# A GNN edge stage: the gathered half of the sum moves from TensorE's accumulation to VectorE

## The chip, the cores and the metric

The kernel runs on one core of a Trainium2 chip. The metric is the device time of one execution in microseconds; lower is better. Of the core's engines, TensorE (PE) multiplies matrices, VectorE (DVE) and ScalarE (ACT) work elementwise, GpSimd (POOL) here issues gathers, and SyncE (SP) issues DMAs.

## What is computed

Four graph layers run one after another over 6,250 nodes with 64 features and 200,000 edges (`src`, `dst`); `dst` is sorted. After each layer comes `x = layernorm(x + layer(x))`. The first three aggregate over edges with a dense adjacency. The change touches the fourth only, which works on each edge by itself:

```python
pair = concat(x[src], x[dst])                 # [edges, 128]
h = relu(pair @ W1 + b1)                      # [edges, 64]
interaction = h @ W2 + b2
gated = interaction * sigmoid(interaction @ Wg + bg)
pooled = segment_sum(gated, src) / max(count(src), 1)
```

`pair @ W1` is split ahead of the stage: with W1 = [Wa; Wb] it is `(x @ Wa)[src] + (x @ Wb)[dst]`, two tables with a row per node. The stage sums one row of each per edge.

## The kernel before

Everything ahead of about 2,138 us (sorting the edges by `src`, the adjacency, three layers, the two tables) stays as it is. Then comes the edge stage, the loops at the end of each engine's program.

**Items and groups.** The sorted edges are cut into groups of 512 (G = 4 blocks of P = 128): 391, padded to GR = 392. An item is one group seen from one tile of 128 source nodes; a group that crosses a tile's border is worked on twice, so there are ITEMS = 440. Every engine loops over the items four at a time (`Fori(1, ITEMS // 4)`), behind a prefix that is written out, and each waits for semaphores of the others.

**The five engines for item i:**
- POOL (`gather_group`, L1071) gathers the `dst` rows of a group from the table in HBM into one of RING = 8 slots of BGT, by four indirect DMAs (L1089). Before group g it waits until ACT has copied the group eight earlier out of its slot (L1080 reads the item number, L1081 waits on `b_copied`).
- SP (`load_ids`, L1216) broadcasts the 512 source numbers to all partitions (SROW, four slots).
- DVE makes two one-hot tables: OT (`make_hot_t`, L913: nodes on partitions, 512 edges on columns, bf16) and OS (`make_hot`, L921: edges on partitions, nodes on columns, four instructions). It multiplies interaction and gate (`gated`, L930) and adds the item's sum to its tile's total (`add_sum`, L938).
- ACT takes the item's source rows and its gathered rows to AT and BT (`copy_part`, L1378: L1382 and L1387, four slots each), does the ReLU (`hidden`, L1390) and the sigmoid (`gate`, L1396). Its order is hidden(i), copy_part(i + 2), gate(i - 1).
- PE does three steps, in the order hidden(i), interact(i - 1), sum_edges(i - 2). `hidden` (L1714) fills one bank with h before the ReLU, features on partitions and 512 edges on columns: three bf16 products of AT (the exact sum of three bf16 parts is the f32 row) with OT (L1723), and four f32 products with the identity that add the gathered rows turned round (L1726). `interact` (L1730) multiplies by W2 and by W2 Wg; `sum_edges` (L1740) sums by source node with OS as weights.

An f32 product stands in the trace as two matmuls and two weight loads, a transpose as one of each.

Of the kernel before, what the change touches and what calls it, by code (L numbers as in the profile page):

```python
# [15 lines left out]
P = 128  # L16
NODES = 6250
EDGES = 200000
D = 64
# [64 lines left out]
G = 4  # L84
GROUPS = -(-EDGES // (P * G))
ITEMS = GROUPS + NT - 1
# [51 lines left out]
def build_gnn(nc, x_in, src_in, dst_in, w0, b0, u1, v1, w2l, b2l, w1, b1, w2, b2, wg, bg, out):  # L138
# [11 lines left out]
    with ExitStack() as ctx:  # L150
# [151 lines left out]
        BT = ring(4, G * D, F32)  # L302
        AT = ring(4, 3 * D, BF16)
# [94 lines left out]
        ot_ready = sem("ot_ready")  # L398
        os_ready = sem("os_ready")
        h_ps_ready = sem("h_ps_ready")  # L400
        h_ready = sem("h_ready")
        g_ps_ready = sem("g_ps_ready")
        gate_ready = sem("gate_ready")
# [46 lines left out]
        def _(e):  # L450
# [462 lines left out]
            def make_hot_t(i, rnd, s, first):  # L913

                e.wait_ge(srow_landed[s], 16 * rnd + 16)
                if not first:
                    e.wait_ge(h_ps_ready, i - 1)
                e.tensor_scalar(OT[:, s % 2, :], SROW[:, s, :], part_f[:, 0:1], None,
                                ALU.is_equal).then_inc(ot_ready, 1)

            def make_hot(i, s, first):  # L921

# [22 lines left out]

            e.wait_ge(total_zeroed, 1)
            e.sem_inc(sum_taken, 1)
            for i in range(4):
                make_hot_t(i, 0, i, i < 2)
                if i >= 2:  # L950
                    gated(i - 2, i % 2, i < 4)
                if i >= 3:
                    add_sum(i - 3, (i - 3) % 2)
                make_hot(i, i, True)
            with e.Fori(1, ITEMS // 4) as r:
# [6 lines left out]
            for i in (ITEMS - 2, ITEMS - 1):  # L962
                gated(i, i % 2, False)
            for i in range(ITEMS - 3, ITEMS):
                add_sum(i, i % 2)
# [271 lines left out]
        def _(e):  # L1237
# [19 lines left out]
            for k, n in enumerate(turns):  # L1257
                s = plan[n]
# [147 lines left out]
            for i in range(4):  # L1406
                hidden(i, i % 2, i < 2)
                copy_part(i + 2, (i + 2) % 4, i < 2)
                if i:
                    gate(i - 1, (i - 1) % 2, i < 3)  # L1410
            with e.Fori(1, ITEMS // 4) as rnd:
# [5 lines left out]
            gate(ITEMS - 1, (ITEMS - 1) % 2, False)  # L1417
            for half in range(2):
                root(f"var3_{half}", ROOT[half], ROOT[half + 1])

# [2 lines left out]
        def _(e):  # L1423
# [287 lines left out]
                pair_products(g, g % 4, 0)  # L1711


            def hidden(i, s, first):  # L1714

                u = s % 2
                e.wait_ge(at_ready, i + 1)
                e.wait_ge(ot_ready, i + 1)
                e.wait_ge(b_copied, i + 1)
                if not first:  # L1720
                    e.wait_ge(h_ready, i - 1)
                for k in range(3):
                    e.matmul(ps[0:D, u, :], AT[:, s, k * D:(k + 1) * D], OT[:, u, :], start=(k == 0), stop=False,  # L1723
                             skip_group_check=True)
                for j in range(G):
                    ins = e.matmul(ps[0:D, u, j * P:(j + 1) * P], BT[:, s, j * D:(j + 1) * D], ident[:], start=False,  # L1726
                                   stop=(j == G - 1), skip_group_check=True)
                ins.then_inc(h_ps_ready, 1)

            def interact(i, u, first):  # L1730
# [19 lines left out]
                ins.then_inc(sum_ready, 1)  # L1750

            e.wait_ge(dve, mark["a_split"])
            for i in range(4):
                hidden(i, i, i < 2)
                if i >= 1:
                    interact(i - 1, (i - 1) % 2, i < 3)
                if i >= 2:
                    sum_edges(i - 2, i - 2, i < 4)
            with e.Fori(1, ITEMS // 4) as rnd:
                for s in range(4):  # L1760
                    i = 4 * rnd + s
                    hidden(i, s, False)
                    interact(i - 1, (s + 1) % 2, False)
                    sum_edges(i - 2, (s + 2) % 4, False)
            interact(ITEMS - 1, (ITEMS - 1) % 2, False)
            for i in (ITEMS - 2, ITEMS - 1):
                sum_edges(i, i % 4, False)


# [21 lines left out]
```

## Time and profile before

| | us |
|---|---|
| median of 3 runs | 4979.79 (4962.83 to 4997.39) |
| the profiled execution, its own time | 4984.49 |
| its span, from the first to the last instruction | 4982.5 |
| mean granted TensorE clock | 0.791 of 2.4 GHz |

How to read it: the span is what the views of the trace cover; the 2 us around it belong to the time too. The granted clock has two levels, 1.0 (2.4 GHz) and 0.5 (1.2 GHz); a mean between them is a mixture in time. A matmul's end is modelled, so a group's busy time is more than the step from one start to the next.

### The profile page before, as it was taken

What the parts mean: (1) busy time and instruction counts of PE and PEld (TensorE: products, weight loads), DVE (VectorE), ACT (ScalarE), POOL (GpSimd) and SP (SyncE); (2) the same over time, 40 slices, a digit from 0 to 9 for tenths busy, and PEclk for the clock granted to TensorE, in tenths of its full rate; (3) what the DMA queues carried; (4) which work ended last, traced back from release to release, by engine and by line L of the source; (5) the groups of instructions that cost most, each with busy time, mean ns of one, the idle gap of its engine ahead of it and who ended that gap; (6) DMA issues with size and microseconds to landing.
All of it is one profiled execution on the core that took longest, in us unless ns stands there. A gap on an engine that the chain in (4) does not pass through costs nothing.

```text
span 4982.5 us, 126573 instructions
## 1 busy us (share of the span) xinstructions
PE 4026.6 (81%) x39351; PEld 3132.2 (63%) x39352; DVE 2185.9 (44%) x6634; ACT 1756.9 (35%) x3890; POOL 1586.4 (32%) x1694
## 2 busy tenths in 40 slices
PE   6872688888798989858888977878888887979785
PEld 3441344444598989846677766767666666767664
DVE  9998899999502121222222222222222222222224
ACT  7861588888400000122222222222222222222222
POOL 0000100000000000165555555555555555555553
PEclk9985899999899999967666677676676667576767
DMA  1000122222598888611111111111111111111111
GB/s 39 4 2 9 68 109 103 103 103 106 230 337 315 317 299 314 225 36 40 38 41 40 38 39 39 40 39 39 40 40 39 38 38 39 39 38 38 39 39 32
DMA packets 182862, 444.87 MB, mean 89 GB/s; under 512 B 52923, under 2 KB 111555, under 8 KB 156959
## 3 DMA queue, kind: packets, MB, share of 16 engines
q1 hardware_dynamic: 131503, 387.98, 22.5%
q0 software_dynamic: 51040, 53.55, 5.0%
q8 instruction: 105, 1.72, 0.1%
q10 hardware_dynamic: 144, 1.05, 0.1%
q14 instruction: 70, 0.57, 0.0%
HBM read 356.29 MB, written 86.12 MB: 89 GB/s over the span
## 4 chain that ended last, share of the span: by engine, by line
PE 52%; DVE 14%; another core or an unknown queue 11%; issue 10%; ACTq 6%; ACT 4%; DMA 1%; DVEq 1%; POOL 0%; SPq 0%; PEldq 0%; POOLq 0%
PE ps L1576 13%; PE ps L1726 9%; PE ps L1748 8%; DVE x L558 7%; PE ps L1736 7%; PE ps L1723 7%; PE ps L1550 6%; DVE rows L712 3%; ACTq L1379 2%; ACTq L1385 2%; ACTq L1384 2%; ACT stage L1306 1%; ACT ps L1290 1%; ACT x L1400 1%
## 5 line engine op out<-in xcount | busy, mean ns | idle before, releaser
L1089 POOL DMA_INDIRECT x<-b_table,gidx x1568 | 1485.9, 948 | 1294.7 <-ACT x L1387 778.5
L934 DVE TENSOR_TENSOR x<-x,ps 128x256 f32<-128x256 f32 x440 | 185.2, 421 | 1586.9 <-ACT x L1400 1420.2
L1394 ACT ACTIVATE x<-ps,b1col 64x512 f32<-64x512 f32 x440 | 298.7, 679 | 1551.9 <-remote 797.4
L1736 PE MATMUL ps<-w2cat,x 65*128 65x128 f32 x3520 | 685.5, 351 | 107.6 <-ACT x L1394 80.0
L1726 PEld LDWEIGHTS ps<-ident,x 128*64 128x64 f32 x3520 | 609.9, 189 | 215.8 <-issue 181.4
L1550 PE MATMUL ps<-rows 128*128 128x448 bf16 x2272 | 617.1, 400 | 147.9 <-DVE rows L712 67.9
L1726 PE MATMUL ps<-ident,x 128*64 128x128 f32 x3520 | 687.3, 355 | 54.5 <-issue 53.9
L1736 PEld LDWEIGHTS ps<-w2cat,x 65*128 65x128 f32 x3520 | 579.7, 249 | 229.5 <-issue 134.0
L1748 PE MATMUL ps<-x 128*128 128x65 f32 x3520 | 630.8, 339 | 114.2 <-DVE x L934 96.3
L1723 PE MATMUL ps<-x 128*64 128x512 bf16 x1320 | 530.5, 528 | 206.0 <-issue 155.2
L1748 PEld LDWEIGHTS ps<-x 128*128 128x128 f32 x3520 | 605.4, 259 | 140.6 <-DVE x L934 123.8
L1550 PEld LDWEIGHTS ps<-rows 128*128 128x128 bf16 x2272 | 328.8, 145 | 436.0 <-issue 310.1
L712 DVE TENSOR_SCALAR rows<-iota_c,x 128x448 bf16<-128x448 bf16 x2272 | 578.2, 329 | 27.0 <-PE ps L1550 25.4
L1576 PE MATMUL ps<-x,rows 128*128 (+1 forms) x13230 | 413.5, 194 | 48.3 <-issue 30.5
L1576 PEld LDWEIGHTS ps<-x,rows 128*128 128x128 bf16 x13230 | 402.8, 99 | 59.1 <-issue 53.5
L1306 ACT ACTIVATE stage<-ps 128x448 bf16<-128x448 f32 x700 | 387.6, 557 | 119.0 <-PE ps L1550 110.1
L558 DVE TENSOR_TENSOR x<-x 128x512 f32<-128x512 f32 (+5 forms) x570 | 394.2, 749 | 16.2 <-ACT x L1267 10.6
L1290 ACT ACTIVATE ps<-zero_col 128x448 f32<-128x448 f32 x707 | 395.7, 570 | 0.0
L926 DVE TENSOR_SCALAR x<-iota_f,stage 128x128 f32<-128x128 f32 x1760 | 393.6, 300 | 0.1
L1723 PEld LDWEIGHTS ps<-x 128*64 128x64 bf16 x1320 | 136.9, 133 | 339.5 <-issue 267.4
L1387 ACT ACTIVATE x<-x 128x256 f32 x442 | 184.1, 416 | 430.7 <-issue 376.0
L1576 PE MATMUL ps<-x 128*128 (+1 forms) x8820 | 272.0, 193 | 22.3 <-issue 22.2
(271 smaller groups left out, 2602.0 us busy)
## 6 DMA issues: line engine op xcount, KB each, us to landing
rows<-adjacency SPq DMA_DIRECT2D x90, 1024.0 KB, 5.2
adjacency<-stage SPq DMA_DIRECT2D x50, 1568.0 KB, 5.2
x<-adjacency SPq DMA_DIRECT2D x60, 1024.0 KB, 5.3
x<-src_rows SPq DMA_DIRECT2D x440, 128.0 KB
rows<-adjacency SPq DMA_DIRECT2D x90, 544.0 KB, 4.8
x<-adjacency SPq DMA_DIRECT2D x60, 544.0 KB, 5.4
x<-b_table,gidx POOLq DMA_INDIRECT x1568
key_rows<-x ACTq DMA_DIRECT2D x1, 1024.0 KB, 4.4
```

The source lines that it names most:

```text
L558: ins = e.tensor_tensor(view(b, high, down), view(a, 0, down), view(a, 1, down), op)
L712: ins = e.tensor_scalar(hot_dst[:, k, :], iota_c[:], rel_col[:, bass.ds(i0 + k, 1)], None, ALU.is_equal)
L926: ins = e.tensor_scalar(OS[:, s, j, :], iota_f[:], src_items[:, bass.ds(G * i + j, 1)], None, ALU.is_equal)
L1089: e.indirect_dma_start(out=BGT[:, s, j, :], out_offset=None, in_=b_table, in_offset=bass.IndirectOffsetOnAxis(ap=gidx[:, u * G + j:u * G + ...
L1290: e.activation(ps[:, bank, 0:WIN], repeat(zero_col[:], WIN), ACT.Copy).then_inc(evicted, 1)
L1306: e.activation(stage[:, h, v * WIN:(v + 1) * WIN], ps[:, v % RINGW, 0:WIN], ACT.Copy).then_inc(strip_out, 1)
L1550: e.matmul(psf[:, bass.ds(at_bank, WIN)], hot_src[:, k // HOTS, :, k % HOTS], hot_dst[:, k % HOTS, :], start=False, stop=False, skip_group ...
L1576: ins = e.matmul(acc_ps[:, t, :], tile_rows[n][:, c:c + P], x3[:, bass.ds(r * SLOTS + ((layer + 1) % 2 * NTP + n), 1), k * D:(k + 1) * D]. ...
L1723: e.matmul(ps[0:D, u, :], AT[:, s, k * D:(k + 1) * D], OT[:, u, :], start=(k == 0), stop=False, skip_group_check=True)
L1726: ins = e.matmul(ps[0:D, u, j * P:(j + 1) * P], BT[:, s, j * D:(j + 1) * D], ident[:], start=False, stop=(j == G - 1), skip_group_check=True)
L1736: ins = e.matmul(ps[:, 2 + u, j * P:(j + 1) * P], H[0:D + 1, u, j * P:(j + 1) * P], w2cat[:], start=True, stop=True)
L1748: ins = e.matmul(ps[:, 4 + u, 0:D + 1], OS[:, s, j, :], MG[:, u, j, :], start=(j == 0), stop=(j == G - 1))
```

## The change

PE's step `hidden` becomes two steps. `edge_rows(i)` makes the source rows with edges on partitions: for each of the four blocks, OT's 128 columns are the weights and the three parts of AT (64 columns each) the moving side, twelve bf16 products into banks 6 and 7. DVE adds them to the gathered rows in place in BT (`add_b`, new). `turn_rows(i)` turns the sum by four transposes into the bank that held h. Three semaphores are new (`rows_ready`, `b_added`, `turn_passed`; nobody waits for the last). The pipeline is an item longer: PE's order becomes edge_rows(i), turn_rows(i - 1), interact(i - 2), sum_edges(i - 3); DVE's add_b(i - 2), make_hot_t(i), gated(i - 4), add_sum(i - 5), make_hot(i - 1); ACT's hidden(i - 1), gate(i - 2), copy_part(i + 2), with the copy now last. The prefixes are eight items long instead of four. POOL and SP keep their programs. The loops, cut to their core:

```diff
 DVE
+            def add_b(i, s):
+                e.wait_ge(rows_ready, i + 1)
+                e.wait_ge(b_copied, i + 1)
+                e.tensor_tensor(BT[:, s, :], ps[:, 6 + s % 2, 0:G * D], BT[:, s, :], ALU.add).then_inc(b_added, 1)
...
                 if not first:
-                    e.wait_ge(h_ps_ready, i - 1)
+                    e.wait_ge(rows_ready, i - 1)
                 e.tensor_scalar(OT[:, s % 2, :], SROW[:, s, :], part_f[:, 0:1], None,
...
+                    add_b(i - 2, (s + 2) % 4)
                     make_hot_t(i, r, s, False)
-                    gated(i - 2, s % 2, False)
-                    add_sum(i - 3, (s + 1) % 2)
-                    make_hot(i, s, False)
+                    gated(i - 4, s % 2, False)
+                    add_sum(i - 5, (s + 1) % 2)
+                    make_hot(i - 1, (s + 3) % 4, False)
 ACT
-                    hidden(i, s % 2, False)
+                    hidden(i - 1, (s + 1) % 2, False)
+                    gate(i - 2, s % 2, False)
                     copy_part(i + 2, (s + 2) % 4, False)
-                    gate(i - 1, (s + 1) % 2, False)
 PE
-            def hidden(i, s, first):
-                u = s % 2
+            def edge_rows(i, s, first):
                 e.wait_ge(at_ready, i + 1)
                 e.wait_ge(ot_ready, i + 1)
-                e.wait_ge(b_copied, i + 1)
+                if not first:
+                    e.wait_ge(b_added, i - 1)
+                for j in range(G):
+                    for k in range(3):
+                        ins = e.matmul(ps[:, 6 + s % 2, j * D:(j + 1) * D], OT[:, s % 2, j * P:(j + 1) * P],
+                                       AT[:, s, k * D:(k + 1) * D], start=(k == 0), stop=(k == 2))
+                ins.then_inc(rows_ready, 1)
+
+            def turn_rows(i, s, first):
+                e.wait_ge(b_added, i + 1)
                 if not first:
                     e.wait_ge(h_ready, i - 1)
-                for k in range(3):
-                    e.matmul(ps[0:D, u, :], AT[:, s, k * D:(k + 1) * D], OT[:, u, :], start=(k == 0), stop=False,
-                             skip_group_check=True)
+                e.sem_inc(turn_passed, 1)
                 for j in range(G):
-                    ins = e.matmul(ps[0:D, u, j * P:(j + 1) * P], BT[:, s, j * D:(j + 1) * D], ident[:], start=False,
-                                   stop=(j == G - 1), skip_group_check=True)
+                    ins = e.transpose(ps[0:D, s % 2, j * P:(j + 1) * P], BT[:, s, j * D:(j + 1) * D], ident[:])
                 ins.then_inc(h_ps_ready, 1)
```

## Rows read from the trace of the kernel before

**Rows 1.** The page: busy time of the engines; the chain that ended last, by engine
```profile
PE 4026.6 (81%) x39351; PEld 3132.2 (63%) x39352; DVE 2185.9 (44%) x6634; ACT 1756.9 (35%) x3890; POOL 1586.4 (32%) x1694
...
PE 52%; DVE 14%; another core or an unknown queue 11%; issue 10%; ACTq 6%; ACT 4%; DMA 1%; DVEq 1%; POOL 0%; SPq 0%; PEldq 0%; POOLq 0%
```

**Rows 2.** Busy time by stretch: the edge stage but its two ends
```profile
core 0: us, PE busy (x) PEld busy (x) DVE busy (x) ACT busy (x) POOL busy (x), PEclk, DMA share, GB/s
2200.00:4900.00 2700.00, 2271.67 (x11457) 1842.10 (x11457) 746.78 (x2968) 718.17 (x1696) 1433.40 (x1522) 0.69 0.17 39
```

**Rows 3.** The gathers of L1089 in that stretch, and what ended POOL's idle time
```profile
L1089 POOL DMA_INDIRECT x<-b_table,gidx x1509: 938/944/1084, 2200.1 to 4899.5; - x189
...
  ACT x L1387: 767.7, 182
```

**Rows 4.** Busy time by stretch: an item at half clock, one at full clock
```profile
3746.63:3753.36 6.73, 6.73 (x28) 5.59 (x27) 1.82 (x7) 1.73 (x4) 3.70 (x5) 0.50 0.15 39
...
3525.21:3528.79 3.58, 3.58 (x28) 3.05 (x28) 1.72 (x7) 1.77 (x4) 1.75 (x2) 1.00 0.06 18
```

**Rows 5.** Timeline of PE: the steps of the item at half clock
```profile
3746.63 1.49 PE L1723 MATMUL ps<-x 128*64 128x512 bf16 x3
3747.91 1.91 PE L1726 MATMUL ps<-ident,x 128*64 128x128 f32 x8
3749.76 2.08 PE L1736 MATMUL ps<-w2cat,x 65*128 65x128 f32 x8
```

**Rows 6.** Timeline of PE: the steps of the item at full clock
```profile
3525.21 0.83 PE L1723 MATMUL ps<-x 128*64 128x512 bf16 x3
3525.89 1.04 PE L1726 MATMUL ps<-ident,x 128*64 128x128 f32 x8
3526.85 1.16 PE L1736 MATMUL ps<-w2cat,x 65*128 65x128 f32 x8
```

**Rows 7.** Stretches of L1576 alone: 128x128 bf16 weights, 64 moving columns
```profile
1316.20:1319.60 3.40, 3.40 (x64) 3.38 (x64) 0.50 1.01 427
1429.90:1435.40 5.50, 5.50 (x195) 5.50 (x192) 1.00 0.96 337
```

**Rows 8.** Timeline of PE: f32 transposes, L1469 at half clock, L1651 at full clock
```profile
179.88 3.67 PE L1469 MATMUL ps<-ident,x 128*128 128x128 f32 x16 [6.01 <-DVE x L558]
...
2048.51 0.60 PE L1651 MATMUL ps<-ident,X 128*128 128x128 f32 x4
```

**Rows 9.** The instruction nearest to the added one: VectorE on PSUM and SBUF
```profile
L934 DVE TENSOR_TENSOR x<-x,ps 128x256 f32<-128x256 f32 x440 | 185.2, 421 | 1586.9 <-ACT x L1400 1420.2
```

**Rows 10.** Timeline of POOL: two four-gather trains at half clock
```profile
3746.40 0.94 POOL L1089 DMA_INDIRECT x<-b_table,gidx  x1 [1.47 <-issue]
...
3753.21 0.94 POOL L1089 DMA_INDIRECT x<-b_table,gidx  x1 [2.12 <-ACT x L1387]
```

**Rows 11.** Timeline of all engines: an eight-gather train with PE at full clock
```profile
3576.33 0.95 POOL L1089 DMA_INDIRECT x<-b_table,gidx  x1 [1.53 <-issue]
...
3578.05 1.00 PE L1748 MATMUL ps<-x 128*128 128x65 f32 x8
...
3579.66 1.04 PE L1726 MATMUL ps<-ident,x 128*64 128x128 f32 x8
...
3585.04 0.23 DVE L943 TENSOR_TENSOR stage<-stage,ps 128x65 f32 x1 [4.60 <-remote]
3585.15 0.94 POOL L1089 DMA_INDIRECT x<-b_table,gidx  x1 [0.30 <-issue]
...
3587.86 0.68 ACT L1394 ACTIVATE x<-ps,b1col 64x512 f32<-64x512 f32 x1 [7.87 <-remote]
...
3589.91 0.42 ACT L1387 ACTIVATE x<-x 128x256 f32 x1 [0.96 <-issue]
...
3591.11 0.94 POOL L1089 DMA_INDIRECT x<-b_table,gidx  x1 [5.02 <-ACT x L1387]
```

**Rows 12.** Waits in the stretch of rows 2: ReLU for an update that no record explains
```profile
ACT x L1394 <- remote: 786.0, 105, 12.0
```

**Rows 13.** Busy time by stretch: items behind the last gather
```profile
4908.49:4935.00 26.51, 26.48 (x189) 22.21 (x188) 12.10 (x49) 11.44 (x26) 0.00 (x0) 0.93 0.11 25
```

More of the change, by code:

```diff
@@ L400, in build_gnn @@
         h_ps_ready = sem("h_ps_ready")
+        rows_ready = sem("rows_ready")
+        b_added = sem("b_added")
+        turn_passed = sem("turn_passed")
         h_ready = sem("h_ready")
@@ L947, in _ @@
             e.sem_inc(sum_taken, 1)
-            for i in range(4):
-                make_hot_t(i, 0, i, i < 2)
+            for i in range(8):
                 if i >= 2:
[L951 to L955, printed above, removed]
+                    add_b(i - 2, (i - 2) % 4)
+                make_hot_t(i, i // 4, i % 4, i < 2)
+                if i >= 4:
+                    gated(i - 4, i % 2, i < 6)
+                if i >= 5:
+                    add_sum(i - 5, (i - 5) % 2)
+                if i >= 1:
+                    make_hot(i - 1, (i - 1) % 4, i < 5)
+            with e.Fori(2, ITEMS // 4) as r:
                 for s in range(4):
                     i = 4 * r + s
+                    add_b(i - 2, (s + 2) % 4)
                     make_hot_t(i, r, s, False)
-                    gated(i - 2, s % 2, False)
-                    add_sum(i - 3, (s + 1) % 2)
-                    make_hot(i, s, False)
+                    gated(i - 4, s % 2, False)
+                    add_sum(i - 5, (s + 1) % 2)
+                    make_hot(i - 1, (s + 3) % 4, False)
+            make_hot(ITEMS - 1, (ITEMS - 1) % 4, False)
             for i in (ITEMS - 2, ITEMS - 1):
+                add_b(i, i % 4)
+            for i in range(ITEMS - 4, ITEMS):
                 gated(i, i % 2, False)
-            for i in range(ITEMS - 3, ITEMS):
-                add_sum(i, i % 2)
+                add_sum(i - 1, (i - 1) % 2)
+            add_sum(ITEMS - 1, (ITEMS - 1) % 2)
             e.wait_ge(sum_taken, ITEMS + 1)
@@ L1405, in _ @@
             copy_part(1, 1, True)
-            for i in range(4):
-                hidden(i, i % 2, i < 2)
+            for i in range(8):
+                if i >= 1:
+                    hidden(i - 1, (i - 1) % 2, i < 3)
+                if i >= 2:
+                    gate(i - 2, i % 2, i < 4)
                 copy_part(i + 2, (i + 2) % 4, i < 2)
-                if i:
-                    gate(i - 1, (i - 1) % 2, i < 3)
-            with e.Fori(1, ITEMS // 4) as rnd:
+            with e.Fori(2, ITEMS // 4) as rnd:
                 for s in range(4):
                     i = 4 * rnd + s
-                    hidden(i, s % 2, False)
+                    hidden(i - 1, (s + 1) % 2, False)
+                    gate(i - 2, s % 2, False)
                     copy_part(i + 2, (s + 2) % 4, False)
-                    gate(i - 1, (s + 1) % 2, False)
-            gate(ITEMS - 1, (ITEMS - 1) % 2, False)
+            hidden(ITEMS - 1, (ITEMS - 1) % 2, False)
+            for i in (ITEMS - 2, ITEMS - 1):
+                gate(i, i % 2, False)
             for half in range(2):
@@ L1752, in _ @@
             e.wait_ge(dve, mark["a_split"])
-            for i in range(4):
-                hidden(i, i, i < 2)
+            for i in range(8):
+                edge_rows(i, i % 4, i < 2)
                 if i >= 1:
-                    interact(i - 1, (i - 1) % 2, i < 3)
+                    turn_rows(i - 1, (i - 1) % 4, i < 3)
                 if i >= 2:
-                    sum_edges(i - 2, i - 2, i < 4)
-            with e.Fori(1, ITEMS // 4) as rnd:
+                    interact(i - 2, i % 2, i < 4)
+                if i >= 3:
+                    sum_edges(i - 3, (i - 3) % 4, i < 5)
+            with e.Fori(2, ITEMS // 4) as rnd:
                 for s in range(4):
                     i = 4 * rnd + s
[L1762 to L1765, printed above, removed]
+                    edge_rows(i, s, False)
+                    turn_rows(i - 1, (s + 3) % 4, False)
+                    interact(i - 2, s % 2, False)
+                    sum_edges(i - 3, (s + 1) % 4, False)
+            turn_rows(ITEMS - 1, (ITEMS - 1) % 4, False)
             for i in (ITEMS - 2, ITEMS - 1):
-                sum_edges(i, i % 4, False)
+                interact(i, i % 2, False)
+                sum_edges(i - 1, (i - 1) % 4, False)
+            sum_edges(ITEMS - 1, (ITEMS - 1) % 4, False)
 _INS = ["x", "src", "dst", "L0_gnn_W", "L0_gnn_b", "L1_gnn_U", "L1_gnn_V", "L2_gnn_W", "L2_gnn_b",
```

## The prediction

> **What bounds the kernel now.** I read the page first: PE is busy for 81% of the span and holds 52% of the chain that ended last, no other engine over 14% [rows 1]. The change lies in the edge stage, so I then took busy times by stretch. From 2200 to 4900 us PE is busy for 2271.7 of 2700 us at a mean clock of 0.69 of full, DVE and ACT for little over a quarter each, POOL for half [rows 2]. So PE leads, with 428 us of waiting, and less than half the time at full clock: a mean of 0.69 from levels 0.5 and 1.0 is 38%.
>
> The unit of progress is a group of four gathers. 1509 gathers in 2699.4 us [rows 3] are 7.16 us a group; 392 groups make a stage of 2,805 us, 6.38 us for each of 440 items. A single item takes PE 6.73 us at half clock and 3.58 us at full clock, with no gap in either [rows 4]. Their mixture at 38% of the time should have given about 5.0 us (1 over 0.38 / 3.58 + 0.62 / 6.73). What takes the rest?
>
> The third view, POOL against PE, answers. POOL may start a group only when ACT has copied the group eight earlier; I call that a credit. Gathers within a train start 1.25 us apart (0.944 and a gap of 0.30), so a group is 5.0 us of work. At half clock a credit comes every 6.73 us: a train of four, then a pause of 2.12 us, 6.81 us from train to train [rows 10]. At full clock credits come 3.58 us apart, the next is there before the train ends, and eight gathers run in one train. In such a train PE's results become visible late [rows 11]: the L1748 products that start at 3578.05 are over at 3579.05, but the addition that waits for them runs at 3585.04; the L1726 products are over at 3580.70, but the ReLU starts at 3587.86, which is 1.77 us after the train's last gather ended (3585.15 + 0.94). Until then nobody copies, so POOL, out of credits, stops: the next train starts at 3591.11. I call this a hold. The two groups took 3591.11 - 3576.33 = 14.78 us, 7.39 us each, worse than at half clock. Over the stretch ReLU waits 786 us, 105 times, for an update that no record explains [rows 12]. Behind the last gather there are no holds: PE is busy for 26.48 of 26.51 us [rows 13]. So a long train beside PE is what holds; why, the trace doesn't show.
>
> Two paces of about the same size, then: 6.81 us a group without holds and 7.39 with them, mean 7.16.
>
> **What the change does to PE.** Removed per item: three 512-column products, 1.28 us at half clock and 0.68 at full clock, and eight f32 passes, 1.85 and 0.96 us (from start to start of the steps) [rows 5, 6]. Added: twelve bf16 products of 64 columns on 128x128 weights. The adjacency stage runs that very shape, 64 in 3.40 us at half clock and 195 in 5.50 us at full clock, 53 and 28 ns each [rows 7]: 0.64 and 0.34 us. And four f32 transposes: sixteen start within 3.67 us at half clock, four within 0.60 us at full clock; less one's tail of 0.42 and 0.27 us these are steps of 217 and 110 ns [rows 8], so 0.87 and 0.44 us. One more change of step, by the gaps between steps here, some 0.1 us. Item after: 6.73 - 1.28 - 1.85 + 0.64 + 0.87 + 0.1 = 5.2 us at half clock, 3.58 - 0.68 - 0.96 + 0.34 + 0.44 + 0.1 = 2.8 us at full clock. Bounds: the weights of the twelve could be hidden worse than in the adjacency, at worst as slow as one f32 pass each (0.23 us at half clock, 1.85 / 8): then an item saves nothing at half clock.
>
> **What it does to the others.** DVE gains an addition of 256 columns from PSUM and SBUF; the nearest row is the product in `gated`, 421 ns [rows 9]. DVE's busy time goes from 1.8 to 2.2 us an item [rows 4], far below 5.2: hidden, at 0; uncovered it would be 440 x 0.42 = 185 us. Behind its wait for PE stand the one-hots of the next item and `gated`. They aren't late by this, since add_b(i - 2) needs edge_rows(i - 2), which PE ran two items ago, and turn_rows(i - 1) in turn uses an addition that DVE can do while PE is at edge_rows(i). ACT runs the same instructions, but the copy, and so POOL's credit, now stands behind the gate: between 0 (the gate's data are there, and the shift is the same in each item) and 0.4 us a cycle (the sigmoid's 0.36 us uncovered; with some 160 cycles 64 us). I take 0, since PE's updates of ReLU and gate come together at a hold's end. SP's broadcasts hang on `make_hot_t` as before and are four items ahead: 0. The longer pipeline adds an item's step at the start and the end, about 6 us.
>
> **The sum.** If the hold stays, the saving isn't PE's. At half clock the next credit now comes 5.2 us after the last; the train starts 0.78 us after its credit (3591.11 less the copy's end at 3590.33), so the credit is there 4.4 us into a train that lasts 4.7. Trains join at half clock too, and the pace without holds is mostly gone. What is left is how many groups fit in a train before it is held. A cycle of n groups lasts 5.0 n + 4.78 us (14.78 at n = 2): 7.39 us a group at n = 2, 6.59 at n = 3. Now two fit. An item that is 0.76 (full clock) to 1.5 us (half clock) shorter lets a third credit in where PE was early; the bounds are never and always. I take half the cycles, as between two ends without a nearer row: (2 x 7.39 + 3 x 6.59) / 5 = 6.91 us a group, 2,709 us for the stage, 96 us less than now, and 6 us more for the pipeline. From the profiled 4984.5 us that makes 4,894; the median lies 4.7 us lower: **4,890 us**. Its own range is 4,820 (nearly always three) to 4,970.
>
> **A rule that speaks against the hold.** In rows 11 and 12 PE's results wait for gathers to end. The Trainium skill, SBUF — State Buffer, section "Who interferes with whom", says that a DMA never contends with a compute engine, and that only the port pair shared by VectorE and GpSimd does. By that rule the lateness would be no contention with gathers and need not return, and the time would be that of the first rival below; rows 11 and 13 speak against it.
>
> **Rivals.**
> 1. *PE's shorter item comes through.* The mean item falls to 0.78 of its busy time (5.2 / 6.73 and 2.8 / 3.58). PE's busy time over the stage, 2,360 us, becomes 1,841; the waits of 445 us stay: a stage of 2,286, a time of 4,470 us. It would go much the same way if PE stayed at half clock and credits came just too late to join: 440 x 5.2 = 2,288. For it: PE's busy share, and the 26 us without a wait [rows 13]. Against it: full clock already halves an item, and the pace doesn't follow [rows 10, 11]. The gathers alone, 1568 x 1.25 = 1,960 us, bound it from below. Chance 0.22.
> 2. *Slower: all trains join and no third credit gets in.* The place is POOL's train; it decides once items come less than about 5.5 us apart even at half clock (4.7 plus the start of 0.78) while the hold begins too early for a third credit. Each group costs 7.39 us: 2,897 us, 92 us more, with the pipeline 5,080 us. For it: at full clock two is what fits now. Against it: the shorter item. Chance 0.18.
> 3. *The paces only change places* and the mean stays: 4,980 us, within 1%. For it: 6.81 and 7.39 are close. Chance 0.15.
>
> **How the numbers follow.** My forecast has 0.45. The range reaches down to rival 1 and up to most of the way to rival 2: 4,480 to 5,050; bounds from the unknown costs (the weights, the gate) lie inside. A run of this kernel can tell about 1% from no change. Faster by over 1% (below 4,930): 0.40 of the forecast's 0.45 and rival 1 make 0.62. Slower by over 1%: rival 2, 0.18. Within 1%: 0.20.
>
> **What would show it.** In the profile after: the twelve products in steps of 53 and 28 ns, the four transposes in steps of 217 and 110, an item with no gap of 5.2 or 2.8 us. The addition near 0.42 us, with PE's transposes hardly waiting for it. In POOL's timeline, trains of eight and twelve gathers, with trains of four rare, and ReLU waiting for unexplained updates until about 1.7 us after a train's end. I am wrong if trains join and nothing is held (rival 1), if hardly any train has twelve (rival 2), or if PE waits for the addition item after item, which would put DVE on the path.

## The result and the profile after

The changed kernel takes 5,076.65 us (5,051.55 to 5,088.55, ten runs), the kernel before 4,996.76 on the same chip: a ratio of 1.0164, 95% interval [1.0138, 1.0189], slower by 1.6 per cent. The forecast was 4,890; the second rival's 5,080 is what came. The profiled execution took 5,071.51 us, its span 5,069.8.

The page of the kernel after: busy time of the engines, TensorE's granted clock in forty slices of the span, the chain that ended last.

```profile
PE 3976.5 (78%) x41551; PEld 3335.8 (66%) x41552; DVE 2335.7 (46%) x7074; ACT 1766.5 (35%) x3890; POOL 1586.5 (31%) x1694
...
PEclk9985899999899999855555555555555555555555
...
PE 44%; another core or an unknown queue 16%; issue 15%; DVE 15%; ACTq 4%; ACT 3%; DVEq 1%; DMA 1%; POOL 0%; SPq 0%; PEldq 0%; POOLq 0%
```

Beside [rows 1] PE's share of the chain fell from 52 to 44 per cent, and two entries that no work explains, the unknown queue and "issue", grew from 21 to 31. The clock's row is 5 all through the edge stage. The kernel after, busy time by stretch (the stage, one item, and the items behind the last gather):

```profile
2200.00:4900.00 2700.00, 2154.88 (x13245) 1975.08 (x13245) 870.67 (x3319) 709.77 (x1658) 1395.39 (x1482) 0.50 0.15 38
3616.19:3620.99 4.80, 4.80 (x33) 4.68 (x34) 1.81 (x7) 1.44 (x4) 2.09 (x3) 0.50 0.16 39
4981.00:5035.00 54.00, 51.47 (x318) 50.06 (x316) 20.49 (x79) 19.62 (x41) 0.00 (x0) 0.50 0.04 10
```

The clock is 0.50 where [rows 2] had 0.69. An item without a gap takes 4.80 us, less than the 6.73 at half clock in [rows 4], but more than the 3.58 at full clock. So the change did shorten PE's work. PE's waits in the same 2,700 us (what waited for what: total, times, longest, in us), and then the groups of ReLU and of the addition (busy time, mean ns of one | idle time before them and what ended it):

```profile
PE ps L1773 <- issue: 264.6, 260, 2.5
PE ps L1752 <- issue: 92.2, 149, 1.9
PE ps L1741 <- issue: 73.4, 103, 1.9
PE ps L1761 <- issue: 68.3, 143, 1.1
PE ps L1752 <- DVE x L928: 14.3, 31, 1.1
```

```profile
L1410 ACT ACTIVATE x<-ps,b1col 64x512 f32<-64x512 f32 x415 | 280.6, 676 | 1093.3 <-remote 1018.5 <-issue 38.2 <-PE ps L1761 22.4
...
L928 DVE TENSOR_TENSOR x<-ps,x 128x256 f32<-128x256 f32 x415 | 174.0, 419 | 434.7 <-remote 422.3 <-issue 6.3
```

PE waits 499 us for nothing that the profile shows and 14 for the new addition, which takes the 0.42 us that was expected. ReLU's unexplained waits grew from 786 us [rows 12] to 1,018. A timeline of the kernel after shows where they lie. First a train of twelve gathers, then the starts of a train of four, of one of eight and of the first one, of forty-four, each with an instruction of another engine that started when a late update reached it ("remote"):

```profile
3593.38 0.94 POOL L1105 DMA_INDIRECT x<-b_table,gidx  x1 [4.92 <-ACT x L1403]
...
3597.58 0.84 PE L1741 MATMUL ps<-x 128*128 128x64 bf16 x12
3598.24 1.04 PE L1752 MATMUL ps<-ident,x 128*64 128x128 f32 x4
3599.07 1.91 PE L1761 MATMUL ps<-w2cat,x 65*128 65x128 f32 x8
3601.93 0.27 PE L1773 MATMUL ps<-x 128*128 128x65 f32 x1 [0.94 <-issue]
3603.35 0.27 PE L1773 MATMUL ps<-x 128*128 128x65 f32 x1 [1.16 <-issue]
3605.45 0.27 PE L1773 MATMUL ps<-x 128*128 128x65 f32 x1 [1.83 <-issue]
3606.88 0.27 PE L1773 MATMUL ps<-x 128*128 128x65 f32 x1 [1.17 <-issue]
3607.11 0.94 POOL L1105 DMA_INDIRECT x<-b_table,gidx  x1 [0.30 <-issue]
3608.98 0.27 PE L1773 MATMUL ps<-x 128*128 128x65 f32 x1 [1.83 <-issue]
3609.68 0.27 PE L1773 MATMUL ps<-x 128*128 128x65 f32 x1 [0.43 <-issue]
3610.55 0.22 DVE L952 TENSOR_TENSOR stage<-stage,ps 128x65 f32 x1 [9.89 <-remote]
3610.69 0.68 ACT L1410 ACTIVATE x<-ps,b1col 64x512 f32<-64x512 f32 x1 [8.37 <-remote]
...
3614.20 0.94 POOL L1105 DMA_INDIRECT x<-b_table,gidx  x1 [6.15 <-ACT x L1403]
3619.91 0.42 DVE L928 TENSOR_TENSOR x<-ps,x 128x256 f32<-128x256 f32 x1 [2.22 <-remote]
3623.33 0.94 POOL L1105 DMA_INDIRECT x<-b_table,gidx  x1 [4.44 <-ACT x L1403]
3634.82 0.68 ACT L1410 ACTIVATE x<-ps,b1col 64x512 f32<-64x512 f32 x1 [7.91 <-remote]
...
2120.20 1.09 POOL L1105 DMA_INDIRECT x<-b_table,gidx  x1 [0.15 <-POOL gidx L1085]
2182.20 0.42 DVE L928 TENSOR_TENSOR x<-ps,x 128x256 f32<-128x256 f32 x1 [0.85 <-remote]
```

Three things are to be seen. Within one step of PE, where no wait stands between the products, they come one by one, 0.7 us or two and three times that apart (1.42, 2.10, 1.43, 2.10, 0.70), where they otherwise follow each other every 0.2 us: PE waits there for nothing that the profile shows, as if instructions, and not only answers, reached it late. This begins late in a train: in trains of eight and of twelve the first such gap of over 0.4 us opened 7.7 and 8.1 us after the start (medians of 104 and 29 trains); 34 of 43 trains of four had none. And the hold's end moves away from the last gather as the train gets longer: 5.71 us after the train's start for four gathers, 11.49 for eight, 17.17 for twelve, 62.00 for forty-four. The last less the first, over the forty gathers between them, is 56.29 / 40 = 1.41 us a gather, while POOL issues one every 1.25. Over all trains the medians of the last late update are 5.84, 11.67, 17.31 and 62.03 us (the same 1.41), in the kernel before 5.74, 11.64 and 62.06. The prediction's "1.77 us after the last gather's end" was that of eight gathers only.

POOL's cycles, worked out from all gathers' starts and ACT's copies from 2200 us on in the two traces (a train ends where POOL is idle for over 0.5 us; only the most frequent kinds are listed):

```
train, copies in its cycle    before: cycles, mean us    after: cycles, mean us
 4 gathers, 1 copy                100      6.65               12      8.73
 4 gathers, 2 copies               20     10.21               31      9.29
 8 gathers, 2 copies               94     13.63              102     14.03
 8 gathers, 3 copies               24     16.13               12     16.38
12 gathers, 3 copies                0                         29     20.61
```

The short cycles of one group at 6.65 us are gone. In their place are cycles of three groups at 20.61 / 3 = 6.87 us a group, and more of those in which a train of four has to cover two items. From the first to the last gather a group takes 7.10 us before and 7.29 after; 392 x 0.19 = 74 us, and most of the 87 that the profiled runs differ by. By length of train, one of eight took 7.06 us a group before and takes 7.14 after, one of four 7.25 before and 9.13 after.

### The profile page after: what moved, and what is told of

Its sections match the earlier page's. It is cut to its first block, busy times and chain, and to the rows that moved or that the text cites. A ratio compares the mean times of both kernels' runs of the same rounds, so it can differ in the third digit from the quotient of the medians.

```text
span 5069.8 us, 132781 instructions
## 1 busy us (share of the span) xinstructions
PE 3976.5 (78%) x41551; PEld 3335.8 (66%) x41552; DVE 2335.7 (46%) x7074; ACT 1766.5 (35%) x3890; POOL 1586.5 (31%) x1694
## 3 DMA queue, kind: packets, MB, share of 16 engines
q0 software_dynamic: 51040, 53.55, 4.5%
## 4 chain that ended last, share of the span: by engine, by line
PE 44%; another core or an unknown queue 16%; issue 15%; DVE 15%; ACTq 4%; ACT 3%; DVEq 1%; DMA 1%; POOL 0%; SPq 0%; PEldq 0%; POOLq 0%
PE ps L1595 13%; PE ps L1761 9%; DVE x L561 7%; PE ps L1773 7%; PE ps L1569 6%; PE ps L1752 4%; DVE rows L715 4%; PE ps L1741 3%; ACTq L1401 1%; ACTq L1395 1%; ACTq L1400 1%; ACT stage L1322 1%; PE ps L1488 1%; ACT ps L1306 1%
## 5 line engine op out<-in xcount | busy, mean ns | idle before, releaser
L1773 PE MATMUL ps<-x 128*128 128x65 f32 x3520 | 825.1, 398 | 279.7 <-issue 270.0
L1773 PEld LDWEIGHTS ps<-x 128*128 128x128 f32 x3520 | 818.1, 328 | 295.5 <-issue 273.8
L1761 PE MATMUL ps<-w2cat,x 65*128 65x128 f32 x3520 | 898.4, 423 | 91.4 <-issue 69.4
L1761 PEld LDWEIGHTS ps<-w2cat,x 65*128 65x128 f32 x3520 | 814.4, 329 | 177.3 <-issue 129.9
L1752 PE MATMUL ps<-ident,x 128*64 128x128 f32 x1760 | 479.7, 410 | 144.8 <-issue 104.1
L1741 PEld LDWEIGHTS ps<-x 128*128 128x128 bf16 x5280 | 391.9, 140 | 127.5 <-issue 126.3
L1741 PE MATMUL ps<-x 128*128 128x64 bf16 x5280 | 388.8, 242 | 106.4 <-issue 88.5
L928 DVE TENSOR_TENSOR x<-ps,x 128x256 f32<-128x256 f32 x440 | 184.4, 419 | 495.0 <-remote 482.4
L952 DVE TENSOR_TENSOR stage<-stage,ps 128x65 f32 x440 | 98.0, 223 | 633.2 <-remote 399.2
L1752 PEld LDWEIGHTS ps<-ident,x 128*64 128x64 f32 x1760 | 239.1, 159 | 211.0 <-issue 179.1
```

Of the source, the lines that this page charges most:

```text
L1741: ins = e.matmul(ps[:, 6 + s % 2, j * D:(j + 1) * D], OT[:, s % 2, j * P:(j + 1) * P], AT[:, s, k * D:(k + 1) * D], start=(k == 0), stop=( ...
L1752: ins = e.transpose(ps[0:D, s % 2, j * P:(j + 1) * P], BT[:, s, j * D:(j + 1) * D], ident[:])
L1761: ins = e.matmul(ps[:, 2 + u, j * P:(j + 1) * P], H[0:D + 1, u, j * P:(j + 1) * P], w2cat[:], start=True, stop=True)
L1773: ins = e.matmul(ps[:, 4 + u, 0:D + 1], OS[:, s, j, :], MG[:, u, j, :], start=(j == 0), stop=(j == G - 1))
```

## The experiments

Theory H: the trains of gathers hold the other engines, and this sets the pace whatever PE's step costs. Its rivals: theory C, the new PE step keeps the clock low and that is the loss; and that the longer pipeline or ACT's order makes the waits. H was later narrowed to H3, a backlog of 1.41 us a gather, against H2, that only a long enough interval ends a hold. Time per group is always the time from the first to the last gather of a trace over 392.

**Without gathers (E1, E2).** Both kernels, with gathers for the first eight groups only; POOL's waits for landings are set to what those eight bring, and ACT copies what they left, so that the results are not those of the reference:

```diff
                 for j in range(G):
...
+                    if not first:
+                        continue
                     e.indirect_dma_start(
```

> The changed kernel without the gathers of groups 8 to 391 (their rows are left out: ACT copies what the first eight groups left in BGT). Theory H (the gathers' trains hold the other engines): PE's waits for instructions and the late updates go, and items run without a gap. Theory C (the changed PE step itself keeps the clock at its half level): the clock stays at 0.50, an item takes 4.8 us as behind the last gather, the stage 440 x 4.8 = 2,112 us instead of 2,857, the time about 4,330 us. Rival to C (the clock is low only because PE is held up so often): the clock rises to 1.0, an item takes 2.7 to 2.8 us, the time is about 3,450 us. Rival to H (the waits are the longer pipeline's own): the waits stay, about 5,070 us.

> The kernel before, without the gathers of groups 8 to 391. H: items run without a gap. Their pace shows what PE's old step costs by itself: at full clock, as behind the last gather, 3.58 us an item, a stage of 1,575 instead of 2,805 us, a time of about 3,755 us; at half clock 6.73 us, 2,961 us, about 5,140 us. C expects full clock here and half clock in the changed kernel, so that without gathers the changed kernel is the slower one by some 570 us. Rival to C: both at full clock and the changed kernel the faster one by some 300 us.

One run each: 3,339.59 us changed, 3,783.93 old. Busy time by stretch, the changed kernel (the stage, one item), then the old one:

```profile
2200.00:3150.00 950.00, 947.48 (x11802) 938.90 (x11798) 743.85 (x2952) 590.29 (x1476) 4.13 (x12) 1.00 0.20 51
2176.72:2179.24 2.52, 2.52 (x35) 2.52 (x34) 1.98 (x8) 1.61 (x4) 0.00 (x0) 1.00 0.22 60
```

```profile
2200.00:3600.00 1400.00, 1397.39 (x10530) 1184.32 (x10529) 680.47 (x2728) 675.92 (x1561) 3.64 (x13) 1.00 0.14 37
```

PE runs without a gap in both, at full clock. Theory H holds, theory C falls: the new step alone doesn't keep the clock low. The change is worth 444 us where PE is the bound, 2.52 us an item instead of 3.58. It is the gathers that take this away.

**Transposes put back to products (E3).**

```diff
-                    ins = e.transpose(ps[0:D, s % 2, j * P:(j + 1) * P], BT[:, s, j * D:(j + 1) * D], ident[:])
+                    ins = e.matmul(ps[0:D, s % 2, j * P:(j + 1) * P], BT[:, s, j * D:(j + 1) * D], ident[:],
+                                   start=True, stop=True)
```

> The changed kernel with the four transposes put back to f32 products with the identity (eight passes; the same values). Theory Ct (the transposes keep the clock low): the clock is mixed again, a mean of 0.6 to 0.7, items of 5.8 us at half and 3.1 us at full clock; holds go on, the time is 4,890 to 5,000 us. Theory Ce (the twelve small products keep it low): the clock stays at 0.50, the item is 5.8 us and PE has 1.0 us more work in each than in the changed kernel. Were PE's item the bound, that makes 440 us more. H with Ce: trains of four come apart again, since a credit now comes later than a train's end, and the time is no longer than the changed kernel's, 4,750 to 5,080 us, though PE does more.

Measured: 5,167.5 us, a ratio of 1.0327 [1.0279, 1.0374], 7.58 us a group. Busy time by stretch:

```profile
2200.00:4900.00 2700.00, 2184.52 (x14278) 1954.65 (x14278) 842.36 (x3181) 690.00 (x1588) 1338.05 (x1421) 0.62 0.15 37
```

The clock came back to 0.62, as Ct said, so the transposes have a part in the low clock while PE is held up. But the time is longer than the changed kernel's, which neither theory had. Trains of four came apart again (81 in place of 44, at 7.12 us a group), but trains of eight took 15.6 us in place of 14.3. As the run has a higher clock and four more passes of work an item at once, it doesn't tell what the clock alone costs. The ratios are compared, each against the kernel before on the same chip; the medians of that kernel ran from 4,995 to 5,095 us from chip to chip.

**Pauses behind a group (E4 to E7, E9, E11).** POOL writes a few columns that nobody reads, behind every fourth gather; one or two memsets, of 500 or 100 columns:

```diff
                     ).then_inc(b_landed[s], 16)
+                for k in range(2):
+                    if not first or u or k:
+                        e.wait_ge(paused, 2 * g + k)
+                        e.sem_inc(passed, 1)
+                    e.memset(idle[:, 0, 0:500], 0.0).then_inc(paused, 1)
```

> The changed kernel with two small memsets on POOL behind every group of gathers, a pause of about 1.1 us that keeps trains from joining (6.1 us from group to group at least). H (only a train longer than a group is held): PE's held instructions and late updates go, the stage takes 392 x 6.1 = 2,390 us, the time is about 4,600 us at a clock of 0.50. Rival H2 (what counts is how much is gathered in all, or a longer pause is needed): the late updates stay and the time is 5,050 us or more.

Measured: 4,897.44 us, 0.9803 [0.9767, 0.9838]: faster than before, though POOL does more. The pause came out longer than planned: 6.79 us from group to group in POOL's timeline (3621.83 to 3628.62), 6.85 on the median, 6.93 over the stage:

```profile
3618.73 0.94 POOL L1107 DMA_INDIRECT x<-b_table,gidx  x1 [0.30 <-issue]
3619.67 0.63 POOL L1115 MEMSET x<- 128x500 f32 x1
3620.45 0.51 POOL L1115 MEMSET x<- 128x500 f32 x1 [0.15 <-issue]
3621.83 0.95 POOL L1107 DMA_INDIRECT x<-b_table,gidx  x1 [0.86 <-issue]
...
3628.62 0.95 POOL L1107 DMA_INDIRECT x<-b_table,gidx  x1 [0.86 <-issue]
```

PE's waits that nothing explains fell from 499 us in 2,700 to 35 in 2,500. H stands; the clock stayed at 0.50.

> The changed kernel with one memset of 500 columns behind every group of gathers. In the run with two of them a group took 6.83 us, POOL's own work, and nothing was held. Theory H (a train that is broken by a pause isn't held): one memset less is 0.9 us less, 5.9 us a group, a stage of 2,320 us, a time of about 4,520 us, and PE's waits for instructions stay away. Rival H2 (a pause of at least 1.8 us is needed): the late updates come back, trains run together, about 4,950 to 5,080 us.

> The changed kernel with one memset of 100 columns behind every group: a pause of about 0.5 us, 5.5 us a group. H without a lower limit of the pause: PE becomes the bound, 4.8 us an item at half clock, 440 x 4.8 = 2,112 us, or POOL with 392 x 5.5 = 2,156 us: a time of about 4,360 us. H2: the pause is too short to end a train for the other engines, the late updates come back, 4,900 us or more.

> The kernel before with one memset of 500 columns behind every group, 5.9 us a group at least. H: nothing is held here either, and the old PE step sets the pace: at half clock 440 x 6.73 = 2,961 us, at full clock POOL's 2,320 us; as the clock was full for 38 per cent of the stage before and full throughout without gathers, something between, 2,320 to 2,960 us, a time of 4,500 to 5,140 us. It tells what the change is worth once nothing is held: if H holds and the clock stays low in both, the changed kernel with the same pause is the faster by up to 640 us; if the clock is full here, both take POOL's time.

E5: 1.0030 [1.0016, 1.0044]; E6: 1.0097 [1.0055, 1.0139]; E7: 0.9995 [0.9973, 1.0017]. All three stayed held. The sizes were misjudged: a single memset begins where POOL waits 0.3 us anyway, so it adds little, and the shortest cycle of a group was 5.38 us in E5 and E7 and 5.06 in E6. That fits the 1.41 us: four gathers need 5.62, so nothing is emptied in 5.38.

> The changed kernel with two memsets of 100 columns behind every group, about 6.4 us from group to group at least. In the trace of the changed kernel the last late update comes 5.84 us after the start of a train of four gathers, 11.7 after that of eight, 17.3 for twelve, 62.0 for forty-four: about 1.41 us of something for each gather, which POOL issues every 1.25 us. Theory H3 (a backlog of gathers at 1.41 us each; the others are held while there is one): 6.4 us a group leaves it 0.5 us empty each time, holds stay away, the stage takes 392 x 6.4 = 2,510 us, some 350 us less than the changed kernel's, a ratio of about 0.945. Rival H2 (at least the 1.0 us that the long pause left empty is needed): trains are held as in the changed kernel, a ratio of 1.0 or more.

> The kernel before with the long pause (two memsets of 500 columns), 6.83 us a group at least, with which the changed kernel had no holds and a ratio of 0.980. H: no holds here either. The old step takes 6.73 us at half clock, 7.55 us a group of 1.12 items, so PE is the bound there (440 x 6.73 = 2,961 us, about 5,170 us on a chip where the kernel before takes 5,000), at full clock POOL is (392 x 6.83 = 2,680 us, about 4,880 us). The difference from the changed kernel with the same pause is what the change is worth without holds: 0 to 290 us.

E9: 4,765.33 us, 0.9347 [0.9327, 0.9367], 6.59 us a group. E11: 4,874.98 us, 0.9560 [0.9539, 0.9580], 6.89 us a group, beside 6.93 and 4,897 of the changed kernel with that pause. H3 holds for the first, and in E11 POOL's pace was the bound for the old PE step too.

**Even spacing (E10, E12, E13, E14, E17, E18).** One memset behind each gather, of 300 to 430 columns, with a wait for the memset before it. E10, the first, has 100 columns and another wait, for the memset of the same place in the group before, which lets a memset lie in the time that POOL waits anyway. The edit of E17 and E18:

```diff
                     ).then_inc(b_landed[s], 16)
+                    if not first or u or j:
+                        e.wait_ge(paused, G * g + j)
+                        e.sem_inc(passed, 1)
+                    e.memset(idle[:, 0, 0:360], 0.0).then_inc(paused, 1)
```

> The changed kernel with one memset of 100 columns behind every gather: starts about 1.54 us apart, 6.2 us a group, and no longer pause between groups. H3: 1.54 is more than 1.41, so that no backlog grows even in a long train, holds go, the stage takes about 2,420 us, a ratio of about 0.93. Rival (only an interval between trains ends a hold): trains of any length are held, a ratio of 1.0 or more.

> The changed kernel with one memset of 300 columns behind every gather. The run with 100 columns gave starts 1.31 us apart and was held, so it didn't reach the 1.41 us that the theory asks for; 300 columns make 1.47 us, 5.9 us a group. H3 (backlog of gathers at 1.41 us each): hardly any backlog, holds go, a stage of 392 x 5.9 = 2,313 us, a time of 4,500 to 4,560 us where the kernel before takes 5,000 to 5,095, a ratio near 0.89. Rival (only an interval of about half a microsecond with nothing left of a group ends a hold): held as before, a ratio of 1.0 or more.

> The changed kernel with one memset of 430 columns behind every gather, starts 1.58 us apart, 6.3 us a group. H3: no backlog, 392 x 6.3 = 2,480 us, a ratio of about 0.925, slower than with 1.47 us if that is long enough already. Rival (an interval between groups is needed): a ratio of 1.0 or more.

> The kernel before with the same spacing of 1.58 us. H3: no holds; PE's old item is 6.73 us at half and 3.58 us at full clock, so at the mixture that it had with the long pause (0.70) PE can follow POOL's 6.3 us a group, and the ratio is 0.925 to 0.94; the change is then worth nothing as long as POOL's pace is the bound. If PE falls back to half clock it is the bound with 7.55 us a group, a ratio of 1.03.

> The changed kernel with one memset of 360 columns behind every gather: starts 1.52 us apart, 6.1 us a group. At 1.48 us trains of any length ran, but a group took 6.46 us, since PE still waited for instructions often; at 1.59 us POOL's pace came through, 6.35 us. If a little room over 1.41 us is what is needed, 6.1 to 6.2 us a group and a ratio of 0.93; if the waits for instructions come back here too, 0.945 to 0.95.

> The kernel before with gathers 1.52 us apart, the spacing at which the changed kernel had no holds, 6.12 us a group and a ratio of 0.930. If POOL's pace is the bound here as well, 0.930 to 0.935: the change is worth nothing even at the best spacing. If PE's old item is the bound (6.73 us at half clock is 7.55 us a group, 3.58 us at full clock 4.0; a third of the time at full clock or more is needed to follow 6.1 us), 0.94 to 0.97: the shorter item is then worth what lies between.

| | gathers apart, us | us | ratio, interval | us a group |
|---|---|---|---|---|
| E10, changed | 1.31 | 5,145.76 | 1.0088 [1.0065, 1.0111] | 7.49 |
| E12, changed | 1.48 | 4,757.87 | 0.9482 [0.9440, 0.9525] | 6.49 |
| E17, changed | 1.53 | 4,652.62 | 0.9304 [0.9269, 0.9338] | 6.30 |
| E13, changed | 1.59 | 4,740.35 | 0.9458 [0.9419, 0.9497] | 6.54 |
| E14, old | 1.59 | 4,752.20 | 0.9478 [0.9438, 0.9518] | 6.58 |
| E18, old | 1.53 | 4,652.10 | 0.9151 [0.9120, 0.9182] | 6.33 |

E10's spacing, 3600.15 to 3601.46 in its timeline, came out at 1.31 us instead of 1.54, below 1.41, and it was held (ReLU waited 1,009 us of 2,500 for unexplained updates): a miss of the edit that tells the other side. Timelines of POOL in E10 and in E13:

```profile
3600.15 0.95 POOL L1107 DMA_INDIRECT x<-b_table,gidx  x1 [5.45 <-ACT x L1409]
3601.10 0.20 POOL L1114 MEMSET x<- 128x100 f32 x1
3601.46 0.95 POOL L1107 DMA_INDIRECT x<-b_table,gidx  x1 [0.17 <-issue]
```

```profile
3601.37 0.95 POOL L1107 DMA_INDIRECT x<-b_table,gidx  x1 [1.35 <-issue]
3602.32 0.47 POOL L1114 MEMSET x<- 128x430 f32 x1
3602.96 0.95 POOL L1107 DMA_INDIRECT x<-b_table,gidx  x1 [0.16 <-POOL x L1114]
```

In E12, E13 and E17 some 90 gathers ran with starts at most 1.8 us apart, so no interval between groups is needed. E12's expected 0.89 was missed: at 1.48 us PE still had unexplained waits of 195 us in 2,400, half a microsecond at a time, and ReLU waited 771 us for unexplained updates. So 1.41 us is not itself a spacing without holds: 1.48 us is above it and still has late updates. In the changed kernel ReLU's are down to 2 us at 1.53 us (E17) and gone at 1.59 (E13); in the old one they were 262 us at 1.53 (E18) and gone at 1.59 (E14). In E13 PE waits at one step only, the one behind ReLU, and ACT has no "remote" among its waits; nearly all of them are for the gathered rows. ReLU's wait in E12, then PE's and ACT's waits in E13:

```profile
ACT x L1416 <- remote: 770.7, 223, 5.8
...
PE ps L1767 <- issue: 223.7, 170, 5.1
PE ps L1767 <- ACT x L1416: 102.0, 66, 3.9
...
ACT x L1409 <- POOLq L1106: 1648.3, 367, 8.7
ACT x L1409 <- issue: 37.3, 46, 1.0
```

E17 (changed) and E18 (old) ran on different chips, where the kernel before took 5,001 and 5,093 us: their times are equal, their ratios 0.015 apart in favour of the old kernel, and neither is a comparison on one chip. E13 and E14 are: the changed kernel is 12 us ahead there, 0.25 per cent. With POOL as the bound the change is worth next to nothing. E17 and E18 are the fastest versions found, 7 and 8.5 per cent under the kernel before on their chips; the pauses bring this, not the change.

**ACT's order (E8, E15).** The changed kernel with the old order, and the old kernel with the new one:

```diff
 E8 (the changed kernel)
-                    gate(i - 2, s % 2, False)
                     copy_part(i + 2, (s + 2) % 4, False)
+                    gate(i - 2, s % 2, False)
 E15 (the kernel before)
-                    copy_part(i + 2, (s + 2) % 4, False)
                     gate(i - 1, (s + 1) % 2, False)
+                    copy_part(i + 2, (s + 2) % 4, False)
```

> The changed kernel with ACT's old order in the loop: the copy, which is POOL's credit, ahead of the gate again. The prediction put this term at 0, with bounds of 0 to 64 us. If the place of the copy doesn't matter: the time of the changed kernel, 5,050 to 5,090 us. If the credit comes late by the gate after every hold: about 64 us less, 5,010 us. Rival: an earlier credit joins trains more often, and the time is the same or longer.

> The kernel before with one part of the change alone: ACT's copy, POOL's credit, behind the gate. In the changed kernel the old order made the time 1.2 per cent longer and trains of twelve went from 30 to 1. If the late copy is what lets a third group in, it does so here too, where PE's item is longer: trains of twelve appear and the ratio is 0.98 to 0.99. If a late credit only delays: 64 us more at most, a ratio of 1.00 to 1.013, and more trains of four.

E8: 5,218.76 us, 1.0282 [1.0258, 1.0305]; trains of twelve fell from 30 to 1. E15: 5,038.84 us, 1.0070 [1.0043, 1.0097]; trains of twelve rose from 0 to 18, trains of four from 120 to 139, and it was slower all the same. So the late copy makes trains of twelve in both kernels. It costs 0.7 per cent in the old one. In the changed one it saves 1.2 per cent by the ratios (1.0282 against 1.0164) and 142 us by the times; E8 ran on another chip than the changed kernel itself, so only the sign is sure. None of the expectations had both.

**Half the rows (E16).** `out=BGT[0:D, s, j, :]`, and the index from 64 partitions; the rows of the other 64 are left out, so the result is not that of the reference:

> The changed kernel with gathers of 64 rows instead of 128 (the rows of the other 64 partitions are left out), as many gathers as before and no pause. If the backlog is made by the rows (1.41 us are 128 of them), a gather drains in about 0.7 us and none grows: no holds, PE's waits for instructions go, PE's item is the bound, 2.5 to 4.8 us, or POOL's 5.0 us a group where a gather still takes 1.25 us (392 x 5.0 = 1,960 us and more): 3,500 to 4,400 us. If each gather costs the same whatever its rows: held as before, 5,050 us or more.

One run: 5,115.95 us beside 5,001.37, held as before, 7.41 us a group. Timeline of its first train of forty-four, start and the last late update:

```profile
2117.13 1.02 POOL L1105 DMA_INDIRECT x<-b_table,gidx  x1
...
2179.03 0.42 DVE L928 TENSOR_TENSOR x<-ps,x 128x256 f32<-128x256 f32 x1 [0.84 <-remote]
```

61.90 us, as with all rows. So it isn't the rows or their bytes that count: the gathers' queue moved 27.86 MB in place of 53.55. But its packets stayed at 51,040, 32 for each gather, so the run doesn't tell the number of gathers from the number of packets.

## Why the prediction was wrong, point by point

- **What bounds the stage: right in its place, incomplete in its law.** Holds by joined trains set the pace; E1, E4 and E9 show it by taking trains or gathers away. The law is not a fixed 1.77 us but 1.41 us a gather, as if gathers were worked off more slowly than POOL issues them, with the other engines, from about 8 us into a train on, getting a step about every 0.7 us until it is done. What it is that is worked off, no run shows.
- **PE's item: too long by a little.** Forecast 5.2 and 2.8 us, measured 4.80 (after) and 2.52 (E1). The products take 0.66 us an item in the timeline above (3597.58 to 3598.24), the transposes 0.83, as forecast; the two unchanged steps came out 0.3 us shorter at half clock, and the 0.1 us for one more change of step wasn't there.
- **The addition, hidden: right.** 0.42 us, and PE waited 14.3 us for it in 2,700.
- **ACT's copy behind the gate, at 0 to 0.4 us a cycle: wrong in sign.** E8 shows that the late copy saves time here, 60 us by the ratios and 142 by the times.
- **Two paces, 6.81 us a group without holds and 7.39 with them: read from one cycle each.** Over all its trains the kernel before took 7.25 us a group in trains of four and 7.06 in trains of eight. The mean of 7.16 hid this: cycles of four gathers and one copy do take 6.65 us, but those that cover two items take 10.21.
- **Trains join and the pace without holds goes: right.** Cycles of one group and one copy went from 100 to 12.
- **A third group in half of the cycles: the step that failed.** It came in 30 of 144 trains of eight or twelve, about a fifth. The step took an item to be 0.76 to 1.5 us shorter, comparing new with old at the same clock, and kept the mixture of clocks. But in the first 8 us of the trains of eight the clock was 0.74 on the mean in the kernel before (1.0 in the one of [rows 11], half throughout in 20 of 119) and it is 0.50 now in all trains of eight and twelve but one. An estimate from 3.58 and 6.73 us at that mixture makes an old item 4.7 us long there; the new one takes 4.80. So where the third credit had to come, an item didn't get shorter. The clock and the item are shown.
- **Why the third group seldom fits: argued, not shown.** Two figures speak for the lost clock: PE itself is held from about 8 us into a train on, which by estimate leaves room for 1.7 items of 4.80 us, but for 2.9 of the forecast's 2.8 us at full clock; and in E15, with the old item, the clock 4 to 8 us into a train was 0.91 in trains of twelve, 0.78 in trains of eight. No run held the clock alone, and E3, with part of the clock back and a longer item, had three trains of twelve. A rival is untested: a new item has 32 matmuls in the trace where an old one has 27, and in a hold each of them can come late.
- **5.0 n + 4.78 us a cycle: right at two, too small at three.** The median of cycles with eight gathers is 14.68 us, but three groups take 20.6 us instead of 19.78, since the hold's end moves out by 0.6 us; 6.87 us a group, not 6.59.
- **The sum.** Groups in trains of eight took 7.14 us, in trains of twelve 6.87, in trains of four 9.13, a kind that the sum didn't have; these 228, 90 and 44 groups make 7.31 on the mean, with the 30 others 7.29, not 6.91. 0.38 x 392 = 149 us of the 187 by which the forecast was short of the median on its chip; that chip's kernel before was itself 17 us above the median that the forecast started from.
- **Rival 2** had the number, 5,080, by 7.39 us for every group and no train of twelve. The number is right partly by luck: thirty such trains came, and trains of four that cover two items paid for them.
- **Rival 1** was right for a kernel without gathers (E1 against E2). The Trainium skill, SBUF — State Buffer, section "Who interferes with whom", has DMA and compute engines apart. Here products that run keep their steps of 0.2 us in a train, which agrees; what comes late beside the gathers are starts and updates. Without gathers (E1) the saving is there, so it is they that undid the rival.

## What to carry to other kernels

Where one engine issues small gathers beside a pipeline of the others, find the rate at which they are worked off (here 1.41 us each, by how late the others are released after trains of different length) and space them wider than that: at 1.48 us updates still came late, at 1.53 (0.28 us more than back to back) the whole gained 7 per cent, and a shorter PE step gained nothing. Before an item's saving is booked, ask in which state (clock, train) the item stands where it matters, before and after. And where a wait is put down to nothing, look whether instructions that don't depend on each other also come late.

## What the hardware showed that was not expected

- A gather costs the others 1.41 us whether it has 128 rows or 64 (62.00 / 44 and 61.90 / 44 us), though POOL shows it busy for 0.94 us only. The Trainium skill, Perfetto Trace Analysis, section "DMA Instruction — SWDGE (GPSIMD)", says that the profile ends such an instruction when its descriptors are written, not when the data has moved. The trace agrees as far as it goes: releases run on for 1.1 us behind the end of four gathers and 7.2 us behind that of forty-four.
- In the later part of a train, PE's independent products start 0.7 us apart or a multiple of it. At a spacing of 1.59 us this is gone.
- PE stayed at half clock with the transposes in it when it was held or waited now and then, even from 4981 to 5035 us with 51.47 of 54 us busy, and at full clock with the very same steps in E1. With f32 products in their place the clock was mixed (0.62, E3), and with the old step at the same even spacing it was 0.71 and 0.75 (E14, E18) beside 0.50 (E13, E17). The Trainium skill, TensorE: Matmul & The Clock Gate, section "Part 4: PE-mode transpose", says that full clock doesn't engage for transposes. E3 agrees with it in part, and E1, at 1.00 over 950 us with four of them in each item, doesn't. What decides was not found.
